# Moving one sum of token quarters behind the statistics and norms of two x tiles, at two group starts

**Trace summary.** How to read it: one execution, slowest core, us unless ns; L and a number is a source line. 1 busy time by engine, 2 the same in 40 slices (tenths; PEclk the granted TensorE clock), 3 DMA queues, 4 the chain that set the end, 5 groups by cost and what they waited for, 6 DMA issues and landing times.

```text
span 2816.7 us, 45793 instructions; the slowest of 8 cores (2809.9 to 2816.7 us)
## 1 busy us (share of the span) xinstructions
PE 2744.4 (97%) x14944; PEld 1430.4 (51%) x14944; DVE 1672.4 (59%) x2444; ACT 1113.4 (40%) x1671; POOL 69.1 (2%) x132
## 2 busy tenths in 40 slices
PE   6999999999999999999999999999999999999997
PEld 5566766766854444444444444444444444444443
DVE  5646456455356667666666665675765767443444
ACT  3322323222278888888845333332333321000003
POOL 0000000000000000000100000000000000000000
PEclk9999999999999999999999999999999999999998
DMA  8976676676333444322545645676654664735357
GB/s 211 230 154 179 163 182 201 224 193 189 121 94 91 118 115 114 86 87 76 167 119 169 126 82 93 125 150 110 118 116 80 146 129 161 172 83 116 76 130 272
DMA packets 75522, 392.12 MB, mean 139 GB/s; under 512 B 9376, under 2 KB 9376, under 8 KB 50080
## 3 DMA queue, kind: packets, MB, share of 16 engines
q0 software_dynamic: 19200, 178.79, 34.4%
q1 hardware_dynamic: 56096, 210.41, 21.6%
HBM read 462.51 MB, written 96.53 MB: 198 GB/s over the span
## 4 chain that ended last, share of the span: by engine, by line
PE 91%; DMA 4%; DVE 2%; ACT 1%; issue 1%; DVEq 0%; SPq 0%; ACTq 0%; POOLq 0%
PE ps L929 27%; PE ps L697 21%; PE ps L999 16%; PE ps L829 7%; PE ps L762 7%; PE ps L801 6%; PE ps L835 3%; DMA xe<-x_all 1%; PE ps L641 1%; DMA wk_bf<-raw 1%; PE ps L939 1%; ACT P L1162 1%; PE ps L661 1%; DMA raw<-wvb 1%; DMA raw<-wkb 1%
## 5 line engine op out<-in xcount | busy, mean ns | idle before, releaser
L1162 ACT ACTIVATE P<-ps 128x1024 bf16<-128x1024 f32 x512 | 519.7, 1027 | 93.5 <-PE ps L762 66.3
L929 PE MATMUL ps<-YB,uraw 128*128 128x512 bf16 x1488 | 331.3, 379 | 0.0
L829 PE MATMUL ps<-P,VB 128*128 128x512 bf16 x1024 | 302.6, 380 | 1.5 <-DVE Oun L1462 1.0
L1228 ACT COPY us<-ps 128x512 f32<-128x512 f32 x192 | 112.4, 586 | 445.5 <-PE ps L929 445.5
L1118 ACT COPY sc<-ps 128x256 f32<-128x256 f32 (+1 forms) x258 | 112.6, 437 | 427.5 <-PE ps L697 394.3
L1495 DVE TENSOR_TENSOR R<-P,P 128x1024 bf16<-128x1024 bf16 x256 | 176.7, 691 | 153.0 <-ACT P L1162 145.7
L1675 DVE TENSOR_TENSOR us<-ps,us 128x512 f32<-128x512 f32 x192 | 131.1, 690 | 213.0 <-ACT us L1228 114.6
L929 PE MATMUL ps<-YT,uS 128*128 128x512 bf16 x1024 | 233.5, 381 | 3.4 <-DVE YT L1557 3.4
L929 PEld LDWEIGHTS ps<-YB,uraw 128*128 128x128 bf16 x1488 | 145.6, 98 | 175.6
L762 PE MATMUL ps<-QT,km 128*128 128x512 bf16 x768 | 229.0, 380 | 3.6 <-ACT P L1162 2.4
L999 PE MATMUL ps<-comb,hs 128*128 128x512 bf16 x896 | 223.6, 379 | 0.4 <-DVE us L1675 0.4
(11 more groups left out here) (175 smaller groups left out, 3875.0 us busy)
## 6 DMA issues: line engine op xcount, KB each, us to landing
uraw<-w POOLq DMA_DIRECT2D x31, 2048.0 KB, 16.3
xf<-x_all SPq DMA_DIRECT2D x28, 1024.0 KB, 8.3
draw<-w2b POOLq DMA_DIRECT2D x13, 2048.0 KB, 14.8
raw<-wvb POOLq DMA_DIRECT2D x11, 2048.0 KB, 17.2
vd<-stg SPq DMA_DIRECT2D x16, 1024.0 KB, 17.4
VB<-vd SPq DMA_DIRECT2D x16, 1024.0 KB, 8.1
raw<-wkb POOLq DMA_DIRECT2D x6, 2048.0 KB, 18.8
kd<-stg SPq DMA_DIRECT2D x12, 1024.0 KB, 11.9
```

The costliest lines, as they stand in the source:

```text
L829: last = e.matmul(bank(4 + hh), VB[h % 2][:, t * 128:(t + 1) * 128], P[m % 4][:, hh * 512:(hh + 1) * 512], start=(t == 0), stop=(t == TAU ...
L929: last = e.matmul(bank(b), left, token_part(p, YB, YT, kj, 0, 512), start=(p in ("P1", "P2", "P7") and kj == 0), stop=(kj == 7), skip_grou ...
L1162: e.activation(P[m % 4][:, :], ps[m % 2][:, :], AF.Exp, bias=EXP_SHIFT, scale=EXP_SCALE).then_inc(s_exp, 1)
```

**Timings so far.**

| what | value |
|---|---|
| time, 3 runs | 2823.43 us median (2818.22 to 3342.46) |
| profiled execution, its own time | 2818.21 us |
| its span, slowest core | 2816.7 us |
| spans of the 8 cores | 2809.9 to 2816.7 us |
| TensorE matmul busy | 2744.4 us (97%) |
| VectorE busy | 1672.4 us (59%) |
| ScalarE busy | 1113.4 us (40%) |
| TensorE's share of the chain that ended last | 91% |

**Computes.**

```python
def attn(h):                              # LayerNorm(x) goes in
    q, k, v = (h @ w.T + b for w, b in ((wq, bq), (wk, bk), (wv, bv)))
    return softmax_attention(q, k, v) @ wo.T + bo      # 16 heads of 128
x = x + _layernorm(attn(_layernorm(x)))               # x: (2, 4096, 2048)
# FFN: W1, W3: (8192, 2048), fwht: Walsh-Hadamard over 8192, W2: (2048, 8192)
x = x + _layernorm(fwht(silu(h @ W1.T) * (h @ W3.T)) @ W2.T)   # h = _layernorm(x)
```

**Modification.** In the first key chunk of groups 1 and 2, `token_sum(n, 3)` and the wait ahead of it move from before the statistics and norms of the chunk's two x tiles to behind them. It still stands ahead of the next two totals. Group 3 has no x tiles to normalise, and the place of its sum stays the same in effect. Group 0 makes its sums ahead of the loop.

```diff
                     for w in range(2):
                         total(w, 0, 2)
-                    if n > 0 and d == FIRST[POS[n]]:
-                        e.wait_ge(s_mm, PM * d)
-                        token_sum(n, 3)
                     if n < 3 and kind == "k":
                         m = 8 * (n + 1) + 2 * i
                         x_stats(m)
                         x_stats(m + 1)
                         x_norm(m)
                         x_norm(m + 1)
+                    if n > 0 and d == FIRST[POS[n]]:
+                        e.wait_ge(s_mm, PM * d)
+                        token_sum(n, 3)
                     for w in range(2):
                         total(w, 1, 6)
```

**Outcome.** The kernel needs nearly the same time, 0.22% less.

The changed kernel took 2814.06 us (median), against 2821.49 us for the kernel before, the median of 12 runs of each. The ratio is 0.9978, with a 95% interval of 0.9971 to 0.9986. That is 2821.49 x 0.0022 = 6.2 us less, between 4.0 and 8.2 us: small, but clear of the noise. (A few executions, up to 3342.46 us, in which cores of one die or both showed a lower granted clock, count in the medians and not in the ratios.)

What follows compares the result with a forecast made beforehand. The prediction took TensorE to bound the kernel; 4.6 us of shorter waits and 0.8 us of spared clock loss made about 5.4 us off 2818, giving 2816 us, with a range of 2810 to 2825 us.

Steps and rivals of the forecast that it cites:

- The wait lies on the path that sets the end: At the starts of groups 1 and 2, TensorE's shorter wait shortens the whole kernel, twice: 2 x 2.28 = 4.6 us.
- The norms come 2.28 us earlier and the wait falls to about 0.65 us: At the starts of groups 1 and 2, VectorE's norms come 2.28 us earlier; TensorE's wait shrinks from 2.93 to 0.65 us.
- The product P4, the sum's only reader, finds it and the totals ready: P4 moves from 282.38 to about 280.1 us, or 278.4 us if the clock holds, and meets no new wait.
- The clock's share: After group 1's wait the clock was 0.72, costing some 1.7 us; half counted as spared, 0.8 us.
- The time of 2816 us: Whole kernel: about 5.4 us less of 2818, 0.2%; chance of staying within 2%: 0.98.
- The gain is no more than runs differ among themselves: Whole kernel: the gain of about 5.4 us, 0.2%, does not exceed the differences among runs of one kernel.
- The strongest way to slower: P4 meets unready inputs in both groups, or later weight loads or clock lose the gain: 3 us net, some 2825 us.

**Why the prediction was right in direction and range, and where it missed.**

**The main cause.** VectorE wrote the first normalised x tile of the chunk too late, because a 2.28 us token sum stood ahead of its statistics, and TensorE stood still for 2.92 to 3.01 us at the start of group 1 and again at group 2. A "start" below is one of these two places on one of the 8 cores, 16 in all. With the sum behind the norms it stands still for 0.72 to 0.81 us. That is 5.9 - 1.5 = 4.4 us less standing on every core. The rest of the gain is TensorE's clock. Before, it fell in or after these waits at 11 of 16 starts (called slow below), and the matmuls behind them took longer, 2.35 us for each core; after, it fell at none. Together that is 6.75 us. The projections, from the first transposes of group 0's key chunks to the last projection matmul, became 6.7 us shorter on the average of the 8 traced cores, and the kernel took 2814.06 us against 2821.49 us, a ratio of 0.9978 (0.9971 to 0.9986), or 6.2 us.

**The wait lies on the path that sets the end: right.** Making the sum twice lengthened both waits by 2.4 us, and the kernel by 7.9 us (ratio 1.0028, 1.0016 to 1.0039), so nothing later absorbed it. Moving the sum at group 1 alone shortened the projections by 3.7 us and left group 2's wait at 2.92 to 3.01 us (read on six cores of the trace; its whole time could not be compared).

**The norms come 2.28 us earlier and the wait falls to about 0.65 us: right, a little too much.** It fell to 0.72 to 0.81 us. At group 1 before, the sum began at 265.92 us and the statistics at 268.12 us, so its place on VectorE is 2.20 us, not its listed 2.28 us. With the sum left in place and only the first norm pulled ahead of the second tile's statistics, the wait was 0.80 to 0.88 us. What counts is the moment of that first norm.

**The product P4, the sum's only reader, finds it and the totals ready: right.** The sum and the totals were forecast to end at the same time as the norms and totals before, and P4 to start near 278.4 us. The totals ran from 276.66 to 278.07 us and P4 started at 278.44 us, with no wait.

**The clock's share was mis-sized.** The prediction put the total at 5.4 us: 4.6 us of wait (measured: 4.4 us) and 0.8 us for the clock, half of 1.7 us at one start. It had read one core, where group 1 was slow (granted clock 0.72) and group 2 was not (1.00), and took the second as spared; the half was a guess, and the change spared every start. On the 8 cores group 1 was slow on 6 and group 2 on 5, and a slow start cost 18.8 / 11 = 1.7 us. The term should have been 2.35 us, and the sum with the measured wait 6.75 us. Filling the old wait with 2.75 us of matmuls, with VectorE's order untouched, is what isolates it: no start was slow, and the projections were 2.4 us shorter. The whole time of that kernel (ratio 0.9992, 0.9978 to 1.0006) is compatible with this but doesn't show it by itself.

The Trainium skill, "TensorE: Matmul & The Clock Gate", section "The HAM clock gate (the "warmup" mystery)", says that the throttled clock is the default and that activity releases it. By that rule the clock should hold where the wait is filled with work; the trace agrees, with a granted clock of 1.00 there against 0.72 in the same stretch before.

**The time of 2816 us: close, in part by luck.** The prediction did not say from which time it took its 5.4 us off. Forecast and saving together suppose 2821.4 us for the kernel before, which neither of the two times then known shows: 2823.43 us (median of three) would have given 2818.0 us, and 2818.21 us (the profiled execution) 2812.8 us. The median of 12 runs then came out at 2821.49 us.

**The gain is no more than runs differ among themselves: right for single runs, not for the comparison.** The times of the kernel before that count in the ratio, 2814.63 to 2823.43 us, differ by more than the gain, but the interval of the ratio lies clear of 1.

**The strongest way to slower did not occur.** It had P4 waiting, or the gain lost later to weight loads or the clock. P4 did not wait, and from the last projection matmul to the last matmul of the FFN the 8 cores took 2006.3 us on average after and 2007.6 us before. This 1.3 us is not explained by the change; one trace of each kernel can't tell it from chance, and the four kernels of the experiments lie in between, at 2006.4 to 2007.5 us.

**What to carry to other kernels.**

On an engine that is only 59% busy, the order of its work can still set the time: put first what the bottleneck engine reads next, and behind it what is read last. Read the clock on all cores before sizing a short standstill of TensorE, because of what follows it on some cores and not on others: 2.35 us here, beside 4.4 us of wait. A useful pair of tests is to double the suspected instruction and to fill the wait with harmless matmuls: the first shows whether the wait reaches the end, the second separates the wait from the clock.

**What the hardware showed that was not expected.**

The same standstill has different effects on different cores of one run. In the kernel before a wait of 2.92 to 3.01 us was followed by slow matmuls at 11 of 16 starts, with extra times from 1.2 to 2.8 us. At 5.32 to 5.40 us it was all 16, with 1.4 to 2.9 us extra. At 0.72 to 0.88 us it was none of 38 (16 with the sum moved at both groups, 16 with only the first norm moved, 6 with the sum moved at group 1 alone). About 3 us the waits are not all alike: in the kernel before all 5 waits of 3.01 us were followed by slow matmuls, and 6 of the 11 waits of 2.92 or 2.93 us. In the kernel with the sum moved at group 1 alone it was, at group 2, both waits of 3.00 and 3.01 us and 2 of the 4 shorter ones. What decides among the waits of 2.92 and 2.93 us on which core the clock falls was not tested.
